# Linear attention on TensorE: a loop over a batch of four tiles, without the zero-state products and the unused key-value sums

## What was changed

The turn of TensorE's linear loop goes from two tiles to four, a whole batch, so that the place of a tile in its batch is known where the loop body is written. The state products of groups 1 to 3 are then emitted only for tiles that are not the first of a batch; group 0 stays, as it opens the accumulation in the bank. On the last tile of a batch 14 of the 16 key-value products are left out, and the two that stay carry the signals. The order of the key-value products of the other tiles changes a little. No other engine's code changes.

```diff
--- before.py
+++ after.py
-def program(eng, context, linear, cross, linear_turn=4):
+def program(eng, context, linear, cross):
...
-    unrolled(a, NTILES, 3, WARM, linear_turn)
-    turns(eng, a, NTILES, linear_turn)
-    unrolled(a, NTILES, NTILES, NTILES + 1, linear_turn)
+    unrolled(a, NTILES, 3, WARM)
+    turns(eng, a, NTILES)
+    unrolled(a, NTILES, NTILES, NTILES + 1)
...
@@ -606,17 +606,27 @@
                     if g == GROUPS - 1:
                         last.then_inc(att_full, 1)
 
+        def state_group(t, g):
+
+            for r in range(2):
+                rows = slice(64 * r, 64 * r + 64)
+                for c in range(P // D1):
+                    queries = slice(D1 * c, D1 * (c + 1))
+                    pe.matmul(num_banks[r][queries, g * PV:(g + 1) * PV], phi_qt[rows, t.pair, g, queries], kv_prev[rows, g, :],
+                              start=(g == 0), stop=False, tile_position=(64 * r, D1 * c))
+
+        def later_groups(t):
+
+            for g in range(1, GROUPS):
+                state_group(t, g)
+
         def state_products(t):
 
             wait_apart(pe, att_done, t.count(HG, HG), pe_passed)
             wait_apart(pe, kv_prev_done, t.count(2, 2), pe_passed)
-            for g in range(GROUPS):
-                for r in range(2):
-                    rows = slice(64 * r, 64 * r + 64)
-                    for c in range(P // D1):
-                        queries = slice(D1 * c, D1 * (c + 1))
-                        pe.matmul(num_banks[r][queries, g * PV:(g + 1) * PV], phi_qt[rows, t.pair, g, queries], kv_prev[rows, g, :],
-                                  start=(g == 0), stop=False, tile_position=(64 * r, D1 * c))
+            state_group(t, 0)
+            if t.chunk > 0:
+                later_groups(t)
 
         def numerators(t, j):
 
@@ -629,21 +639,31 @@
                                          start=False, stop=(g == GROUPS - 1 and h == HP * j + HP - 1), tile_position=(0, D1 * c))
             last.then_inc(num_full, 1)
 
-        def key_values(t, j):
-
-            for g in (2 * j, 2 * j + 1):
-                for h in range(HG):
-                    at = (g - 2 * j) * DV
-                    last = pe.matmul(kv_banks[j][D1 * h:D1 * (h + 1), at:at + DV], phi_k[:, t.pair, g * P + D1 * h:g * P + D1 * (h + 1)],
-                                     v_own[:, t.pair, g, h, :], start=True, stop=True, tile_position=(0, D1 * h))
-            last.then_inc(kv_full, 1)
-
         def attention_scores(t):
 
             pe.wait_ge(phi_kt_done, t.count(1, 1))
             pe.wait_ge(phi_qt_done, t.count(1, 1))
             pe.wait_ge(v_done, t.count(1, 1))
             scores(t)
+
+        def key_value(t, g, h):
+
+            at = g % 2 * DV
+            return pe.matmul(kv_banks[g // 2][D1 * h:D1 * (h + 1), at:at + DV], phi_k[:, t.pair, g * P + D1 * h:g * P + D1 * (h + 1)],
+                             v_own[:, t.pair, g, h, :], start=True, stop=True, tile_position=(0, D1 * h))
+
+        def first_heads(t):
+
+            for g in range(GROUPS):
+                for h in range(HG - g % 2):
+                    key_value(t, g, h)
+
+        def key_values(t):
+
+            if t.chunk < TILES_PER_BATCH - 1:
+                first_heads(t)
+            for j in range(2):
+                key_value(t, 2 * j + 1, HG - 1).then_inc(kv_full, 1)
 
         def step(s):
             t = s - LC
@@ -675,8 +695,7 @@
                 state_products(t)
                 for j in range(2):
                     numerators(t, j)
-                for j in range(2):
-                    key_values(t, j)
+                key_values(t)
             t = s - LY
             if t.exists():
                 pe.wait_ge(y_done, t.count(2, 2))
@@ -1745,7 +1764,7 @@
 
         @block.tensor
         def _(pe):
-            program(pe, c[4], a[4], b[4], linear_turn=2)
+            program(pe, c[4], a[4], b[4])
 
 
 def kernel(**inputs):
```

More of the change, by code:

```diff
@@ L187, in program @@
     a = linear(eng)
-    unrolled(a, NTILES, 0, 2, linear_turn)
+    unrolled(a, NTILES, 0, 2)
     unrolled(c, BATCH, BATCH, BATCH + 2)
-    unrolled(a, NTILES, 2, 3, linear_turn)
+    unrolled(a, NTILES, 2, 3)
     unrolled(c, BATCH, BATCH + 2, BATCH + 4)
-    unrolled(a, NTILES, 3, WARM, linear_turn)
-    turns(eng, a, NTILES, linear_turn)
-    unrolled(a, NTILES, NTILES, NTILES + 1, linear_turn)
+    unrolled(a, NTILES, 3, WARM)
+    turns(eng, a, NTILES)
+    unrolled(a, NTILES, NTILES, NTILES + 1)
     b = cross(eng)
-    unrolled(a, NTILES, NTILES + 1, NTILES + 2, linear_turn)
+    unrolled(a, NTILES, NTILES + 1, NTILES + 2)
     for i in range(4):
         unrolled(b, NTILES, i, i + 1)
-        unrolled(a, NTILES, NTILES + 2 + i, NTILES + 3 + i, linear_turn)
+        unrolled(a, NTILES, NTILES + 2 + i, NTILES + 3 + i)
     unrolled(b, NTILES, 4, WARM)
```

## The program it belongs to

```python
x = x + linear_attention(layernorm(x))
x = x + cross_attention(layernorm(x), ctx)
x = x + quantised_ffn(layernorm(x))

# linear attention: B=16, H=16 heads, N=4 chunks, CHUNK=128, D=32
kv = jnp.einsum('bhncd,bhnce->bhnde', phi_k, vh)
zk = phi_k.sum(axis=3)
S_prev = jnp.concatenate([jnp.zeros_like(kv[:, :, :1]), jnp.cumsum(kv, axis=2)[:, :, :-1]], axis=2)
Z_prev = jnp.concatenate([jnp.zeros_like(zk[:, :, :1]), jnp.cumsum(zk, axis=2)[:, :, :-1]], axis=2)
A = jnp.where(mask, jnp.einsum('bhncd,bhnsd->bhncs', phi_q, phi_k), 0.0)
num = jnp.einsum('bhncs,bhnse->bhnce', A, vh) + jnp.einsum('bhncd,bhnde->bhnce', phi_q, S_prev)
den = A.sum(-1) + jnp.einsum('bhncd,bhnd->bhnc', phi_q, Z_prev) + EPS
y = num / den[..., None]
return y @ Wp.T + bp
```

## Baseline

| | |
|---|---|
| measured | 2709.74 us, median of 3 (2707.84 to 2711.83) |
| profiled execution | 2708.84 us, span 2707.0 us |
| TensorE matmul | 2637.1 us busy (97%), 31126 instructions |
| TensorE weight load | 2183.9 us (81%), 31126 |
| VectorE | 1690.0 us (62%) |
| ScalarE | 1463.9 us (54%) |
| GpSimd | 1326.8 us (49%) |
| granted TensorE clock, mean | 0.99 |
| DMA queue 8, instructions | 63 packets, 1.03 MB |
| DMA queue 14, instructions | 32 packets, 0.26 MB |

### Its profile

The page is one execution under the profiler, slowest core; times in us unless marked ns, Lnnn a source line. Parts: engine busy times, 40 slices in busy tenths (PEclk is TensorE's granted clock), DMA queues, the critical chain, the costliest instruction groups (busy, mean ns, idle before and its releaser), DMA issues. The chain is left out here.

```text
span 2707.0 us, 83043 instructions
## 1 busy us (share of the span) xinstructions
PE 2637.1 (97%) x31126; PEld 2183.9 (81%) x31126; DVE 1690.0 (62%) x3540; ACT 1463.9 (54%) x3840; POOL 1326.8 (49%) x1727
## 2 busy tenths in 40 slices
PE   8997999999999999998899999999999999999997
PEld 6886778888888888887788888888888888888885
DVE  4655554555445554454477777777777777777765
ACT  3334334333443334433676767666666676666662
POOL 3443221221112221123577777777777777767764
PEclk9998999999999999999999999999999999999998
DMA  5443221111211112112111111111111111111100
GB/s 149 131 130 124 66 94 63 62 62 66 74 62 62 62 64 74 64 54 64 59 47 36 51 50 50 48 48 50 50 50 35 50 56 55 50 35 50 50 24 32
DMA packets 88511, 169.05 MB, mean 62 GB/s; under 512 B 17728, under 2 KB 17728, under 8 KB 88032
## 3 DMA queue, kind: packets, MB, share of 16 engines
q1 hardware_dynamic: 88416, 167.76, 19.0%
HBM read 118.25 MB, written 49.48 MB: 62 GB/s over the span
## 5 line engine op out<-in xcount | busy, mean ns | idle before, releaser
L1367 ACT ACTIVATE stage<-bank,b_shift,b_q_inv 128x121 f32<-128x121 f32 x1024 | 451.8, 467 | 65.9 <-DVE b_shift L1525 65.9
L1244 POOL TENSOR_TENSOR stage<-stage,b_inv 128x484 f32<-128x484 f32 x256 | 260.0, 1025 | 294.4 <-DVE b_inv L1534 294.2
L377 POOL TENSOR_TENSOR a_kv_prev<-a_kv_sum,a_own_head 128x132 f32<-128x132 f32 x128 | 54.6, 448 | 707.8 <-DVE a_kv_sum L509 525.3
L1378 ACT ACTIVATE b_pt<-bank 121x512 f32<-121x512 f32 x256 | 139.8, 600 | 198.0 <-PE bank L1563 198.0
L1367 ACT ACTIVATION_READ_ACCUMULATOR stage<-bank,b_shift,b_q_inv 128x1 f32 x1024 | 223.9, 219 | 0.0
L1520 DVE TENSOR_REDUCE b_top<-bank 128x4 f32<-128x484 f32 x256 | 168.5, 658 | 76.3 <-PE bank L1583 76.3
L212 PE MATMUL bank<-wo_hi,b_ot_hi 128*128 128x512 f32 x512 | 213.9, 418 | 0.0
L1262 POOL TENSOR_TENSOR b_q_inv<-b_q_sum,half 128x16 f32<-128x16 f32 x64 | 213.6, 3338 | 0.0
L212 PE MATMUL bank<-b_wq_hi,xt_hi 128*128 128x512 f32 x512 | 211.6, 413 | 0.0
L212 PE MATMUL bank<-wo_hi,b_ot_lo 128*128 128x512 f32 x512 | 203.3, 397 | 0.0
L212 PE MATMUL bank<-wo_lo,b_ot_hi 128*128 128x512 f32 x512 | 202.0, 394 | 0.0
(11 more groups left out here) (204 smaller groups left out, 7559.1 us busy)
## 6 DMA issues: line engine op xcount, KB each, us to landing
x_t<-in_x_cols SPq DMA_DIRECT2D x64, 256.0 KB, 2.7
x_in<-in_x SPq DMA_DIRECT2D x64, 256.0 KB, 2.9
a_x_res<-in_x SPq DMA_DIRECT2D x64, 256.0 KB, 3.4
x_scratch<-a_x_out SPq DMA_DIRECT2D x64, 256.0 KB, 2.0
x_in<-x_scratch SPq DMA_DIRECT2D x64, 256.0 KB, 2.7
b_x_res<-x_scratch SPq DMA_DIRECT2D x64, 256.0 KB, 2.9
out<-b_y_out SPq DMA_DIRECT2D x64, 256.0 KB, 2.0
keys_scratch<-c_kt SPq DMA_DIRECT2D x16, 488.0 KB, 6.0
```

The source lines that it names most:

```text
L377: pool.tensor_tensor(kv_prev[:, 2 * j:2 * j + 2].rearrange("p g (h c) -> p g h c", h=HP), kv_sum[:, j].unsqueeze(2).broadcast_to([P, 2, HP ...
L1244: pool.tensor_tensor(prob[:, t.pair, slots, 0:KEYS], prob[:, t.pair, slots, 0:KEYS], inv[:, t.pair, slots].unsqueeze(2).broadcast_to([P, 4 ...
L1367: act.activation(prob[:, t.pair, n, 0:KEYS], heads.bank(t, f"sim{g}")[:, (n - 4 * g) * KPAD:(n - 4 * g) * KPAD + KEYS], ACT.Exp, bias=shif ...
L1378: act.activation(pt[0:KEYS, 4 * j:4 * j + 4], tr.bank(t, f"pt{j}")[0:KEYS, :].rearrange("p (h c) -> p h c", h=4), ACT.Copy).then_inc(pt_do ...
```

## Expected

TensorE was taken to bound the loop. Stalls of 13 x 5.2 = 68 us, minus 15 us for left-out products, were put at some 30 us as partly hidden; the forecast was 2757 us, range 2705 to 2800.

## Timing with the edit

The kernel now needs 3.9% more time.

The changed kernel takes 2815.8 us (median of 4, 2805.84 to 2818.88) against 2710.16 us: the ratio is 1.0387, 95% interval 1.0366 to 1.0408. That is 105.6 us slower, where 2757 us had been forecast.

A forecast was written before the change was run, and what follows sets the result against it.

The forecast's parts named there:

- what bounds: TensorE's linear loop: busy for all 64.00 us of four tiles, so its stream's loss or gain is the kernel's.
- the stalls of the written-out steps: Straight-line code just before the loop: TensorE waits 1.68 and 1.80 us for "issue", about 1,280 instructions apart.
- two burst stalls: Dense small matmuls in the loop: if the 2,400-instruction body does not fit, two instruction stalls a turn, 3.5 us.
- one at the jump: Jump back of TensorE's loop: one stall of about 1.7 us in each turn if the body does not fit.
- 5.2 us of stalls a turn: TensorE's loop of four tiles: 3.5 us plus about 1.7 us at the jump, over 13 turns 68 us.
- a net 30 us: Whole kernel: partly hidden stalls make the 68 us minus 15 some 30 us.
- 15 us for the left-out products: Over 16 batches: 0.60 us of state products and 0.33 us of key-value sums saved per batch, all on the path.

The follow-up runs named there:

- a body of 1657: Changed kernel (turn of four) with each head's four 32-column numerator products written as one 128-column matmul: 2949.82 us, ratio 1.0891.
- 1345: Changed kernel (turn of four) with numerators and state products both written as one 128-column matmul for four of 32: 2944.72 us, ratio 1.0868.

## Review

### Why the change made the kernel slower, and where the prediction was right and wrong

**The main cause.** TensorE's loop body of four tiles no longer fits in what the engine holds of its code, so each turn fetches the body again, and TensorE, the bounding engine, stands still at three places of every turn. Before, the body was 1292 instructions, almost nothing was fetched in the loop (one packet, in its third turn; 63 in the whole execution), the jump took 0.21 us, and TensorE was busy for all of 700 us there. After, it is 2425 instructions, with 11 packets between any two jumps (197 in all), a jump of 3.3 to 3.8 us, and 59.1 us of waits in the same 700 us. Two pairs of kernels with the same sums from fewer instructions separate the size from the turn. With a body of 1657 the turn of four still fetched (9 packets a turn) and took 2949.8 us, 15 us more than a turn of two with the same wide products. With 1345 it fetched nothing in the loop and took 2944.7 us, 22 us less than its turn of two. The turn of four alone, with nothing left out, took 2866.6 us. So neither the left-out products nor the turn of four as such is the loss, but the size of the body.

**The sum.** A full-clock turn took 70.77 us against 64.53 us for four tiles before. With the 0.67 us that a held loop gains from the left-out products (64.4 to 63.0 us per four tiles, for two pairs of them), the stalls cost 6.9 us: some 2.1 us in the numerators of the second tile (3.69 us to the transposes against 1.57), 2.0 in those of the fourth (3.40 against 1.38), and 2.75 at the jump (from the last v matmul to the first of the output projection 4.17 us in the mean of 12 jumps, against 1.42). The mean turn was 73.1 us, 2.3 us more. Over 13 turns this makes 90 and 30 us, less 0.67 us for each of 16 batches, 11 us: 109 us, where the two spans differ by 108.6. That it comes out so close is in part luck, as there are 12 jumps back and not 13, and some of the tiles lie outside the loop. Counted directly, the 48 tiles between the first jump and the last took 876.7 us against 774.2 before, so 102.4 us of the loss lie there.

**Right: what bounds.** The prediction held that TensorE alone bounds the loop, so that its stream's gain or loss is the kernel's. Leaving products out in the held loop shortened the kernel with no new wait, and the stalls lengthened it. It was wrong that no other engine comes near half: VectorE was busy for 31.95 of the 64 us. Nothing hung on that.

**Right: the mechanism.** It read the stalls of the written-out steps and the few instruction packets as a body that is held, and expected two burst stalls and one at the jump in each turn. These are in the trace, the one at the jump as two waits that follow each other, and burst stalls of 1.8 to 2.4 us answer to the 1.7 to 1.8 us that it used.

**Wrong: the size of the penalty.** This is the step that failed. The prediction took 5.2 us of stalls a turn, 68 us in all, and put nothing down for the clock. The stalls cost 6.9 us a turn. The jump is the term most mis-sized: 1.7 us supposed, 2.75 measured in the mean, as two waits follow each other at the scores; the two burst stalls together came to 4.1 us instead of 3.5. That is 22 us over 13 turns. The missing term is larger, about 30 us with the somewhat longer stalls of the slower turns: the granted clock was lower for a while after stalls (0.66 in the 10 us from 743 us). Four of the 12 turns between the jumps had the full clock throughout and took 70.8 us in the mean; all 12 took 73.1. The recorded waits of the 12 are only 0.3 us a turn longer than those of the four, so by this estimate 1.9 of the 2.2 us a turn are the clock's; the 51.2 us of the 12 turns at the lower level, at half speed, would cost up to 25.6 us, 2.1 a turn.

The forecast of 2757 us is also no sum of its own terms: 68 less 15 gives 2763 us, and a net 30 us, which it named for partly hidden stalls, gives 2740. Of the jump's own 3.3 to 3.8 us the greater part was indeed hidden behind work already handed to TensorE, but what counts is TensorE's idle time, and that added up in full. So 2757 us and the upper end of 2800 were too low.

**Wrong in size, small: the gain.** It took 15 us for the left-out products from the time their group occupies. With them left out in the held loop of two tiles the kernel took 2688.8 us, 21 us less for 32 pairs: 0.65 us a batch, 10 to 11 us for the change. Leaving out 14 of 16 key-value products saved 0.14 us instead of 0.33, and three groups of state products 0.51 instead of 0.60.

**The limit.** The Trainium skill, "Runtime: NRT & Kernel Launch", section "Instruction fetch mechanics", gives TensorE an instruction memory of 2048 instructions, refilled in blocks of 256. If all of it could hold a loop, a body of 1657 would have been held. The measurement differs: it was fetched again, while 1359 and 1345 were not, so the usable limit in these runs lies between 1359 and 1657, as far as size alone decides. It may be lower than the memory because the engine fetches ahead past the jump. A body of 1657 instructions is 6.5 such blocks and can touch at most 8, yet every turn of it moved 9 packets. The 11 packets for 2425 instructions and the 12 for 2577 are no more than such bodies can touch, and say nothing on this. That reading was not tested by itself.

**What stays open.** In the kernel with the turn of four alone the waits after the jump were 44.2 us from 500 to 1200 us against 21.2 us in the changed one, for a body only 6% longer. The traces show why in part: the last fetch before the jump came behind the numerators and not amid them, and only 0.9 to 1.2 us of work was left in hand when the jump began, against 3.3 us. That this comes from where the code falls on the fetched blocks is argued, since no run moved the code without changing it. Nor did any run keep the stalls and hold the clock, so the clock's part of the 30 us is an estimate from turns of one trace.

### What to carry to other kernels

Before a hardware loop is unrolled further to gain a few left-out instructions, count the body on the bounding engine: here 0.65 us a batch was bought with 6.9 us of instruction stalls and about 2 us of lower clock, and a body of 1359 instructions ran free where 1657 did not. The profile shows it in two numbers, the packets of the instruction queue and the waits put down to "issue", and the dense stretches of short instructions and the place after the jump are where to look. If the body is too large, the same work in fewer instructions helps only as far as those instructions are no dearer themselves: with wide products the kernel took over 2930 us in every form.

### What the runs showed of the hardware that had not been expected

- A 128-column numerator product in place of four 32-column ones was far dearer: 32 matmuls took 3.7 us where 128 took 1.1 us. In the kernel of before this change alone gave 2934.8 us, and the granted clock in the loop fell from 1.00 to 0.92 although TensorE was busy all the time. The Trainium skill, "TensorEngine Tiling (Array Packing)", section "Key Properties", has it that different tiles of the array can execute weight loads and matmuls in parallel; the time of the narrow products, 128 in 1.1 us, agrees.

```profile
500.00:1200.00 700.00, 700.00 (x7675) 586.95 (x7677) 289.76 (x664) 224.96 (x384) 114.97 (x208) 0.92 0.15 52
...
707.98 4.36 PE L626 MATMUL bank<-a_v_own,a_att 128*128 128x33 f32 x32
729.76 3.76 PE L626 MATMUL bank<-a_v_own,a_att 128*128 128x33 f32 x32
```

  The rows are of that kernel: busy time by stretch, and two tiles of the timeline. The first shows a tile at a partly lowered clock.

- A jump back cost 0.21 us in every loop of up to 1359 instructions and 3.3 to 3.9 us in those of 1657, 2425 and 2577. A good part of it is hidden where enough long matmuls have been handed over before: 3.3 us of them left a wait of 0.6 to 1.1 us behind most jumps of the changed kernel, and 0.9 to 1.2 us of them left 2.7 to 3.2 us.
- With a body of 1657 instructions every turn moved 9 packets, more than the 8 blocks of 256 that such a body can touch, so the fetch seems to run on past the jump.
- The same left-out products are worth 11 us where the body is held, but 51 us between the two loops of four (2866.6 and 2815.8 us), as they also change where and how long the turn stalls: the wait at the jump was 6.5 us in the mean in the loop that keeps them and 2.75 us in the one that leaves them out, and the granted clock 0.94 against 0.97.
